# A GELU feed-forward stage computed feature-major, with its inner norm folded into the down weights and tokens prepared two batches ahead

### What is the reference?

```python
def absmean(W):                       # every weight becomes -1, 0 or 1
    gamma = mean(abs(W)) + 1e-6
    return sign(W / gamma) * minimum(round(abs(W / gamma)), 1)

def ffn(x, W_fc, ln_w, ln_b, W_proj):  # x: (8, 512, 128)
    h = einsum('btd,hd->bth', x, absmean(W_fc))
    h = gelu(h, approximate=False)
    h = (h - mean(h)) * rsqrt(var(h) + 1e-5) * ln_w + ln_b   # over the 512 features
    return einsum('bth,dh->btd', h, absmean(W_proj))

x = x + layernorm(ffn(layernorm(x), W_fc, ln_w, ln_b, W_proj))
```

### Which lines change?

The inner layer is computed with features on the partitions, which takes the up weights as the stationary operand, so that no transpose is wanted before the down matmuls. The norm of the inner layer is folded: the down weights are multiplied by the gain and centred once in the setup, each token's sum of the layer comes from two columns of ones put beside the down weights (130 columns), and the sum of squares from ACT's Square, two additions on POOL and four small matmuls. The factor and the offset are applied where the down result is read. The hidden layer and the turned tokens have two buffers; tokens are normalised and transposed two batches ahead. The loop over batches is written out.

```diff
         def _(pool):
...
+            def add_squares(t):
+                pool.wait_ge(squared.sem, squared.at(t, FC))
+                if t >= 2:
+                    pool.wait_ge(squares_summed.sem, squares_summed.at(t, -1))
+                nc.gpsimd.tensor_tensor(half_sums[:, :, :], squares[:, 0:2, :], squares[:, 2:4, :], ALU.add).then_inc(
+                    halves_added.sem, 1)
+                pool.wait_ge(halves_added.sem, halves_added.at(t, 1))
+                nc.gpsimd.tensor_tensor(square_sums[:, t % 2, :], half_sums[:, 0, :], half_sums[:, 1, :],
+                                        ALU.add).then_inc(squares_added.sem, 1)
+            norm.power(nc, pool, 0)
+            norm.power(nc, pool, 1)
+            for t in range(BATCH + 1):
+                if t < BATCH:
+                    add_squares(t)
+                if t:
+                    norm_h.power(nc, pool, t - 1)
+                if t + 2 < BATCH:
+                    norm.power(nc, pool, t + 2)
+                if t:
                     norm_y.power(nc, pool, t - 1)
...
         def _(dve):
...
+            def fold_weights():
+                dve.wait_ge(folded.sem, 1)
+                nc.vector.tensor_copy(offset[:, :], PS[:, 0, D:2 * D])
+                nc.vector.memset(w_centred[:, :, D:], 1.0)
+                link(nc.vector.tensor_scalar(centre[:, :], PS[:, 0, 0:D], 1.0 / FF, None, ALU.mult))
+                for f in range(FC):
+                    last = nc.vector.scalar_tensor_tensor(out=w_centred[:, f, 0:D], in0=w_down[:, f, :],
+                                                          scalar=core.ln_w[:, f:f + 1], in1=centre[:, :],
+                                                          op0=ALU.mult, op1=ALU.subtract)
+                last.then_inc(centred_ready.sem, 1)
+            def read_y(t):
+                dve.wait_ge(norm_h.rstd_ready.sem, norm_h.rstd_ready.at(t, 1))
+                for c in range(TILES):
+                    last = nc.vector.scalar_tensor_tensor(out=y[:, c, :], in0=down_of(c),
+                                                          scalar=norm_h.rstd[:, c:c + 1], in1=offset[:, :],
+                                                          op0=ALU.mult, op1=ALU.add)
...
+            for t in range(BATCH + 1):
+                if t:
+                    hidden_statistics(t - 1)     # four operations of 128x4, from the sums in PSUM
+                if t + 2 < BATCH:
+                    norm.statistics(nc, link, x_of(t + 2), 1e-5)
+                if t:
+                    read_y(t - 1)                # and the statistics of the tail norm
+                if t + 2 < BATCH:
+                    apply_norm(t + 2)
+                if t:
+                    add_y(t - 1)
...
         def _(act):
...
+            keep_xt(0)
+            keep_xt(1)
+            for t in range(BATCH):
+                gelu(t, 0)
+                for f in range(1, FC):
+                    gelu(t, f)
+                    square(t, f - 1)             # ACT.Square, 128x512
+                square(t, FC - 1)
+                if t + 2 < BATCH:
+                    keep_xt(t + 2)
...
         def _(pe):
...
+            turn_tokens(0)
+            fold_weights()                       # 8 matmuls of 128x128 into bank 0
+            turn_tokens(1)
+            for t in range(BATCH + 1):
+                if t < BATCH:
+                    up(t)                        # w_up[:, f] stationary, xt[:, t % 2] moving, 512 columns
+                if t:
                     down(t - 1)                  # hidden stationary, w_centred moving, 130 columns
+                    sum_squares(t - 1)
+                if t + 2 < BATCH:
+                    turn_tokens(t + 2)
-                turn_hidden(t)
```

More of the change, by code:

```diff
@@ L696, in gelu_ffn @@
     nc, X, PS, ident = core.nc, core.X, core.PS, core.ident
-    TURNED, DOWN, TOKENS = 4, 4, 5
+    DOWN, TOKENS, SQUARES = 4, 6, 7
+    WIDTH = D + 2
     with ExitStack() as ctx:
@@ L707, in gelu_ffn @@
         w_up, w_down = sb("w_up", [P, FF]), sb("w_down", [P, FC, D])
-        xn, xt = sb("xn", [P, TILES, D]), sb("xt", [P, SEQ])
-        hidden, hidden_n = sb("h", [P, TILES, FF]), sb("h_norm", [P, TILES, FF])
-        hidden_t = sb("h_t", [P, FC, SEQ])
+        gain_cols, offset_cols = sb("gain_cols", [P, FC, P]), sb("offset_cols", [P, FC, P])
+        centre, offset = sb("centre", [P, D]), sb("offset", [P, D])
+        w_centred = sb("w_centred", [P, FC, WIDTH])
+        xn, xt = sb("xn", [P, TILES, D]), sb("xt", [P, 2, SEQ])
@@ L711, in gelu_ffn @@
+        hidden, squares = sb("h", [P, 2, FC, SEQ]), sb("h_squares", [P, FC, SEQ])
+        half_sums, square_sums = sb("half_sums", [P, 2, SEQ]), sb("square_sums", [P, 2, SEQ])
+        mean, mean_squared, variance = (sb(n, [P, TILES]) for n in ("h_mean", "h_mean_squared", "h_variance"))
         y, y_norm = sb("y", [P, TILES, D]), sb("y_norm", [P, TILES, D])
-        link_signal, links = sig("link"), 8
+        link_signal = sig("link")
         setup = sig("setup", 5)
         sums_spread, turned_w, weights_ready = sig("sums_spread"), sig("turned_w"), sig("weights_ready", 2)
+        columns_ready, folded, centred_ready = sig("columns_ready"), sig("folded"), sig("centred_ready")
@@ L718, in gelu_ffn, with down_of @@
         down_summed, y_read = sig("down_summed"), sig("y_read")
         block = ctx.enter_context(nc.Block())
+        def down_of(c):
+            at = c % 2 * WIDTH
+            return PS[:, DOWN + c // 2, at:at + D]
         @block.gpsimd
         def _(pool):
[L723 to L727, removed]
+            def add_squares(t):
[17 more added lines that the diff above has]
+                if t:
@@ L728, in turn @@
                     norm_y.power(nc, pool, t - 1)
-            one_by_one(pool, lambda: norm.power(nc, pool, 0), turn, lambda: norm_y.power(nc, pool, BATCH - 1))
         @block.vector
@@ L738, in _ @@
                                         apply_absolute_value=True).then_inc(setup.sem, 1)
+            for f in range(FC):
+                nc.vector.tensor_scalar(gain_cols[:, f, :], core.ones[:, :], core.ln_w[:, f:f + 1], None, ALU.mult)
+            for f in range(FC):
+                last = nc.vector.tensor_scalar(offset_cols[:, f, :], core.ones[:, :], core.ln_b[:, f:f + 1], None,
+                                               ALU.mult)
+            last.then_inc(columns_ready.sem, 1)
             dve.wait_ge(sums_spread.sem, 1)
@@ L751, in _ @@
                 weights_ready.sem, 1)
-            counted = [0]
+            chain = Chain(dve, link_signal, 0)
+            link = chain.link
             def x_of(t):
@@ L757, in apply_norm @@
             def apply_norm(t):
-                if not (isinstance(t, int) and t == 0):
+                if t:
                     dve.wait_ge(xt_summed.sem, xt_summed.at(t, 0))
                 norm.apply(nc, dve, t, x_of(t), lambda c: xn[:, c, :]).then_inc(xn_ready.sem, 1)
-            def read_y(link, t):
-                dve.wait_ge(down_summed.sem, down_summed.at(t, 1))
-                nc.vector.tensor_copy(y[:, :, :].rearrange("p c d -> p (c d)"), PS[:, DOWN, :]).then_inc(y_read.sem, 1)
+            def fold_weights():
[3 more added lines that the diff above has]
+                link(nc.vector.tensor_scalar(centre[:, :], PS[:, 0, 0:D], 1.0 / FF, None, ALU.mult))
+                for f in range(FC):
+                    last = nc.vector.scalar_tensor_tensor(out=w_centred[:, f, 0:D], in0=w_down[:, f, :],
+                                                          scalar=core.ln_w[:, f:f + 1], in1=centre[:, :],
+                                                          op0=ALU.mult, op1=ALU.subtract)
+                last.then_inc(centred_ready.sem, 1)
@@ new lines, in hidden_statistics @@
+            def hidden_statistics(t):
+                dve.wait_ge(squares_summed.sem, squares_summed.at(t, 1))
+                dve.wait_ge(down_summed.sem, down_summed.at(t, 1))
+                sums = PS[:, DOWN:DOWN + 2, 0:2 * WIDTH].rearrange("p b (c n) -> p b c n", n=WIDTH)[:, :, :, D]
+                link(nc.vector.tensor_scalar(mean[:, :].rearrange("p (b c) -> p b c", c=2), sums, 1.0 / FF, None,
+                                             ALU.mult))
+                link(nc.vector.tensor_tensor(mean_squared[:, :], mean[:, :], mean[:, :], ALU.mult))
+                totals = PS[:, SQUARES, 0:2 * TILES].rearrange("p (c n) -> p c n", n=2)[:, :, 0]
+                link(nc.vector.scalar_tensor_tensor(out=variance[:, :], in0=totals, scalar=1.0 / FF,
+                                                    in1=mean_squared[:, :], op0=ALU.mult, op1=ALU.subtract))
+                nc.vector.tensor_scalar(norm_h.var_eps[:, :], variance[:, :], 0.0, 1e-5, ALU.max,
+                                        ALU.add).then_inc(norm_h.var_ready.sem, 1)
@@ L765, in read_y @@
+            def read_y(t):
[4 more added lines that the diff above has]
```

(77 more changed lines are left out.)

4 lines of the change are left out of this document (2 added, 2 removed).

### Where does the old version spend its time?

One profiled execution on the slowest core, in us unless ns is written; L12 is line 12 of the kernel. 1 busy time (PEld: TensorE's weight loads), 2 busy tenths in 40 slices (PEclk: granted clock), 3 DMA queues, 4 the chain that ended last, 5 costly groups with the idle time before them and its releaser, 6 DMA issues. The chain is left out here.

```text
span 2469.2 us, 42438 instructions
## 1 busy us (share of the span) xinstructions
PE 2012.4 (81%) x12552; PEld 1019.1 (41%) x12714; DVE 1722.5 (70%) x3996; ACT 1061.2 (43%) x1981; POOL 640.8 (26%) x1122
## 2 busy tenths in 40 slices
PE   3687888867648988888888989847998989979996
PEld 1344444435524444444444445322233333327774
DVE  4477767747636776877778776847888888844666
ACT  0454545533314433334333433303666666644342
POOL 1122222211124544544444545520000000000000
PEclk9899989978859999999999999966999999989998
DMA  2400000000012222222222212100000000000000
GB/s 51 107 11 11 10 11 10 10 1 0 0 39 65 65 53 53 63 52 61 55 58 51 60 50 65 40 0 10 12 8 10 9 9 9 9 1 5 8 8 13
DMA packets 91639, 72.01 MB, mean 29 GB/s; under 512 B 22113, under 2 KB 89313, under 8 KB 91489
## 3 DMA queue, kind: packets, MB, share of 16 engines
q1 hardware_dynamic: 91488, 70.25, 11.7%
HBM read 8.60 MB, written 2.10 MB: 4 GB/s over the span
## 5 line engine op out<-in xcount | busy, mean ns | idle before, releaser
L482 ACT ACTIVATE last_probs<-banks 128x512 f32<-128x512 f32 x512 | 282.3, 594 | 161.9 <-PE banks L638 127.4
L361 DVE TENSOR_REDUCE last_neg_max<-banks 128x2 f32<-128x1024 f32 x256 | 309.4, 1221 | 56.9 <-PE banks L548 52.8
L1477 ACT ACTIVATE wide_probs<-banks 128x512 f32<-128x512 f32 (+1 forms) x384 | 200.9, 524 | 338.3 <-PE banks L1577 334.7
L1326 DVE TENSOR_REDUCE wide_neg_max<-banks 128x1 f32<-128x128 f32 (+3 forms) x512 | 229.7, 470 | 82.0 <-PE banks L1499 70.3
L482 ACT ACTIVATE first_probs<-banks 128x512 f32<-128x512 f32 (+1 forms) x384 | 190.4, 523 | 194.1 <-PE banks L638 188.3
L361 DVE TENSOR_REDUCE first_neg_max<-banks 128x2 f32<-128x256 f32 (+3 forms) x256 | 204.2, 821 | 85.6 <-PE banks L552 84.0
L1341 DVE RECIPROCAL wide_inverse<-banks 128x128 f32<-128x128 f32 x256 | 241.3, 946 | 8.8 <-PE banks L1522 8.6
L1577 PE MATMUL banks<-wide_q,wide_k 128*128 128x512 bf16 (+2 forms) x1016 | 205.4, 305 | 9.3 <-DMA wide_q<-wide_max_t 6.8
L1511 PE MATMUL banks<-wide_probs,wide_v 128*64 128x512 f32 (+3 forms) x1024 | 183.9, 460 | 3.2 <-POOL wide_probs L1301 3.2
L638 PE MATMUL banks<-last_q_alone,last_qkt 128*128 128x512 bf16 x483 | 167.7, 389 | 23.0 <-ACT last_probs L482 8.7
L548 PE MATMUL banks<-last_qkt,last_q_alone 128*128 128x512 bf16 x490 | 156.5, 399 | 26.0 <-DVE last_neg_max L361 15.1
(11 more groups left out here) (266 smaller groups left out, 3727.9 us busy)
## 6 DMA issues: line engine op xcount, KB each, us to landing
wide_q<-wide_part_high SPq DMA_DIRECT2D x128, 128.0 KB, 2.4
wide_k<-wide_part_high SPq DMA_DIRECT2D x256, 64.0 KB, 2.0
wide_q<-wide_part_low SPq DMA_DIRECT2D x128, 64.0 KB, 2.0
wide_k<-wide_part_low SPq DMA_DIRECT2D x128, 64.0 KB, 2.0
first_q_alone<-first_qkt SPq DMA_DIRECT2D x32, 128.0 KB, 2.6
last_q_alone<-last_qkt SPq DMA_DIRECT2D x32, 128.0 KB, 2.5
first_q_alone<-first_max_t SPq DMA_DIRECT2D x128, 2.0 KB
wide_q<-wide_max_t SPq DMA_DIRECT2D x128, 2.0 KB
```

The costliest lines, as they stand in the source:

```text
L361: nc.vector.tensor_reduce(s.neg_max[:, g, c, 2 * half:2 * half + 2], PS[:, bank:bank + 2, 0:keys], AX.X, ALU.max, negate=True).then_inc(s. ...
L482: nc.scalar.activation(s.probs[:, n % KEPT * GH + j, 0:width], PS[:, ST + j % 2, 0:width], ACT.Exp, scale=scale).then_inc(s.exp_done.sem, 1)
L1326: nc.vector.tensor_reduce(s.neg_max[:, p, c, a:a + 1], PS[:, n % 2, 0:P * (c + 1)], AX.X, ALU.max, negate=True).then_inc(s.row_max.sem, 1)
L1477: nc.scalar.activation(s.probs[:, sub, 0:width], PS[:, ST + i % 2, 0:width], ACT.Exp, scale=scale).then_inc(s.exp_done.sem, 1)
```

### How fast was the old version?

| what | value |
|---|---|
| median of the runs | 2472.7 us |
| span of the profiled execution | 2469.2 us |
| this stage, first to last VectorE instruction | 536.5 to 681.9 us |
| of 15 us in mid-stage (596 to 611 us), busy: PE, DVE, ACT, POOL | 11.05, 11.39, 5.97, 2.58 us |
| granted TensorE clock in the same stretch | 0.88 of full speed |
| up matmuls of one batch (8 instructions, L861), at full clock and after a wait | 3.6 and 4.5 us |
| down matmuls of one batch (32 instructions, L876) | 3.7 us |
| token transposes of one batch (L855) | 0.60 us |
| one GELU of 128x512 (L826), and the start-to-start distance of ACT operations back to back | 0.60 and 0.50 us |
| ACT table loads in the whole program | 3, of 1.28 us each, one of them in this stage |

### What was predicted before the run?

The stage was taken as bound by a loop of waits, summing to 15.4 us a batch, 15.9 with the clock; with setup and ends it finishes at 680 us instead of 681.9, giving 2471 us, range 2460 to 2484.

### Did it help?

Change in run time: +0.65%.

The changed kernel took 2495.62 us (median of 5 runs, 2490.82 to 2500.17); the kernel before took 2481.62 us (median of 5 runs; the 2472.7 us given ahead of the prediction are the median of the first three of them). The ratio is 1.0065, with a 95% interval of 1.0036 to 1.0094: the change makes the kernel slower by some 16 us, with an interval of 9 to 23 us; the two medians differ by 14.0 us. The profiled execution of the changed kernel has a span of 2489.1 us, against 2469.2 before.

What follows compares the result with a forecast made beforehand.

Steps and rivals of the forecast that it cites:

- the price of TensorE's lower clock in each turn: Changed stage: PE idles some 5 us each period, then starts at a lower clock; 15.4 us a turn becomes 15.9.
- a ring through all four engines: Changed stage: up matmuls wait through PE, DVE, POOL and ACT for the current batch's squares; shorter engine lists bring no gain.
- The length of the ring without the clock: Changed stage: the waits from up matmuls through squares, additions, power, norms and transposes sum to 15.4 us a batch.
- The sum for the stage: Changed stage: setup adds 5 us, filling and draining give back about 7, so it ends at 680 us instead of 681.9.
- Which arm of the ring binds: Changed stage: the loop runs through POOL's additions of squares, 2.35 + 1.28 us and links, 3.8 us.
- Setup and ends: Changed stage: setup adds 5 us before the first up; filling and draining the pipeline give back about 7 us.
- The rival of a table load: ACT, changed stage: Square may not share GELU's table; some eight 1.28 us loads a batch, about 2550 us; slower 0.14.

### Why was the prediction wrong?

The prediction was 2471 us, no change, with a range up to 2484; measured were 2495.6 us and a ratio of 1.0065 (1.0036 to 1.0094). Right was its main claim, against what the removed work suggests: the kernel does not get faster.

The step that failed, and the main cause of the slowdown in the edited stage, is the price of TensorE's lower clock in each turn: put at 0.5 us, measured at 1.7. With the changed kernel's order and useful work left alone, and TensorE's idle time filled with transposes that nobody reads, the clock stayed at full speed and the stage took 142.8 us in place of 154.9; before the change it took 145.9. Two more steps were wrong: the ends of the stage were to give back 7 us and gave 3.5, and the stages that weren't edited were put at no change, where they cost 6.8 us.

Part of the distance from 2471 us is no effect of the change: the forecast started from 2472.7 us, the median of three runs of the kernel before, and five runs of it have a median of 2481.6 us. With 2472.7 us times the ratio the kernel would still be at 2488.8 us, outside the range.

- **Why less work isn't faster: a ring through all four engines. Right.** The prediction said that the shorter lists don't matter, because the written order closes a loop: the up matmuls of the next batch stand behind the token transposes of the one after, these behind VectorE's norm, that behind the read of the down result, and that behind work on squares of the current batch. With only the token norm moved to the front of the turn on VectorE and GpSimd, the stage fell from 154.9 to 128.7 us and a turn from 17.1 to 14.6 us.
- **The length of the ring without the clock: right.** The sum was 15.4 us, against 15.35 us of a turn before. With TensorE's idle time filled by 62 useless transposes, so that its clock stayed at full speed, a turn took 15.40 us. That it came out to the hundredth is partly luck: 0.5 us for the small operations between the end of the additions and the start of the power were left out of the sum, and its other terms were together 0.5 us too long. The change removed 4.4 us of VectorE's work and the hidden transposes (VectorE's busy time fell from 11.5 to 8.5 us a turn), and put a ring of the same length in their place.
- **The clock: the step that failed.** "As TensorE idles some 5 us in each period and then starts at a lower clock, I put 15.9": 0.5 us for the clock. It costs 1.7 us: 17.1 us as changed, 15.4 with the idle time filled. TensorE idles 6.9 us a turn and then works at 1.2 GHz; the first GELU starts 2.0 us after the start of the up matmuls in place of 1.06, and the last Square ends after 6.95 us in place of 5.5. The price was visible before: after an idle time of 4.0 us the up matmuls took 3.6 us in one turn and 4.5 us in the next, and the turns that began with the slow ones lasted 15.7 us against 15.0. So a slow start already cost 0.7 us of a turn there, with less idle time than the new ring has. These are rows of the kernel before:

```profile
594.28 4.51 PE L861 MATMUL banks<-rounded_w_up,rounded_xt 128*128 128x512 f32 x8
...
606.74 3.40 PE L868 MATMUL banks<-ident,rounded_h_norm 128*128 128x128 f32 x16 [3.95 <-DVE rounded_h_norm L128]
...
609.98 3.60 PE L861 MATMUL banks<-rounded_w_up,rounded_xt 128*128 128x512 f32 x8
...
624.97 4.52 PE L861 MATMUL banks<-rounded_w_up,rounded_xt 128*128 128x512 f32 x8
```

- **The sum for the stage leaves out its own turn.** The stage's end at 680 us is 681.9 + 5 - 7: setup and ends alone. That a turn was put 0.55 us longer than before (15.9 against 15.35) isn't in it; over four turns that would be 2.2 us.
- **Which arm of the ring binds: half right.** The loop was said to run through GpSimd's additions of squares. Their cost was right (3.8 us), but with the additions cut to a few columns a turn still took 17.0 us, against 17.1. In the changed kernel TensorE's own list, up matmuls, down matmuls, then sums, ends 9.35 us after the turn's start, the additions end 10.7 us after it, and VectorE's small operations behind TensorE's sums were held back until the additions ended. The two arms are nearly the same length, so that shortening one alone gives little, and the little (0.9 us) was lost to slower up matmuls (5.7 us in place of 4.9).
- **Setup and ends.** The added setup was put at 5 us and measured 5.3 (first up matmul 16.1 us after the stage's start, in place of 10.8). Filling and draining the pipeline were to give back 7 us; they gave 3.5. Two rows of the drain show where time was lost: four normalisations that take 1.11 us took 4.21 us beside GpSimd's additions, and the last down matmuls took 6.48 us in place of 3.75, after 6.3 us of idle. Together: setup +5.3, four mid-stage turns +7.3, ends -3.5, which is the 9.0 us measured (154.9 - 145.9) but for rounding; the ends are what is left when the other two are taken off, and not a measurement of their own.
- **What the prediction didn't see: other stages.** Some 7 us of the 16 lie in stages that were not edited. The loop of the wide attention has a second wait of some 2 us, for nothing that the profile shows, in five of its turns, 10.4 us in all, with TensorE idle meanwhile: 972.7 us in place of 957.8. The stage behind it gave back 8.1 us, 4.8 of them in waits of the same kind. With 83 instructions that compute nothing added to the changed kernel, the second wait vanished, the wide attention took 956.8 us, and the ratio to the kernel before was 1.0031 (1.0018 to 1.0043), which is 7.7 us, about the changed stage's own 9.0. Why the changed program has the second wait stays open: the kernel before, with VectorE's list shifted to the same place, doesn't have it.
- **The rival of a table load.** Square and GELU were feared to need table loads of 1.28 us in turn. The changed kernel has three table loads, as before, so this cost nothing.

### What carries over to other kernels?

When work is taken out and the order changed, first write down for one turn, engine by engine, who stands behind whom, and sum the ring: shorter lists give nothing while the ring is as long as the old turn. Look where work that is prepared ahead stands in the list of every engine that it passes: here it stood behind the previous batch's results, and moving it to the front of the turn was worth 26 us of the stage, more than the whole rewrite cost. Add to the ring what its idle time does to TensorE's clock, with the price of slow turns read from the trace before, and compare the untouched stages too before a difference is put down to the stage that was edited.

### What did the runs show of the hardware?

- Filling part of TensorE's idle time brought 0.1 us a turn: after 3.5 us of filling work and 3.6 us of idle time the token transposes took 1.12 us and the up matmuls 4.8, as without filling work (1.12 and 4.9). Filled up to the next useful work (0.1 us of idle in a turn) it stayed at full clock in the whole stretch (0.66 and 3.6 us). Two edits that took time off the ring but left idle time in it also ended at 17.0 us a turn, with up matmuls slower than in the changed kernel (5.2 and 5.8 us in place of 4.9).
- An addition on GpSimd holds operations of VectorE back, and a small operation can wait for a large one. A 128x4 product of two SBUF operands took 1.09 us beside an addition on GpSimd and 0.16 us without; the same with an operand in PSUM 0.16 us beside it. Four scalings of 128x128 from SBUF to SBUF took 4.13 and 4.21 us in place of 1.11; with the additions cut to a few columns the same four in the drain took 1.11 us. The Trainium skill, SBUF — State Buffer, "SBUF: two separate sides", states that the two engines share a pair of ports as an exclusive lock, and that VectorE operations with two SBUF inputs (against a GpSimd operation that reads SBUF) or in a two-port mode are blocked for the whole of the other's instruction where that one started first; these rows agree, each addition having started 0.06 to 0.2 us earlier.
- A loop that wasn't edited got slower by five waits of some 2.1 us each, which end in nothing that the profile shows, when the program before it changed (957.8 to 972.7 us). That they are waits for instructions is a reading, and no run shows it. The Trainium skill, Runtime: NRT & Kernel Launch, "Instruction fetch mechanics", states that a taken branch whose target isn't among the instructions held forces a fetch before execution goes on. Five waits before, in a loop that jumps back five times, would fit that; why there were two in the changed kernels is not explained by VectorE's place in its list alone, since the kernel before, shifted to the same place, had one.
